# Scores out of the product: fp32 matmuls on the two column halves of TensorE, and a step of two quads

## Chip, cores and metric

The kernel runs on one core of a Trainium2 chip. The metric is the device time in microseconds (us) of one execution, median of the runs given. Engines are called as in the profile: PE is TensorE's matmul, PEld its weight loads, DVE VectorE, ACT ScalarE, POOL GpSimd and SP SyncE, which here only issues DMAs.

## The reference

For each of 2048 batches of 64 rows by 128 (fp32), self attention without a scale, and a residual:

```python
q = jnp.einsum('bmd,de->bme', x, Wq)
k = jnp.einsum('bmd,de->bme', x, Wk)
v = jnp.einsum('bmd,de->bme', x, Wv)
r = jnp.einsum('bmd,de->bme', x, Wr)
scores = jnp.einsum('bme,bne->bmn', q, k)
alphas = jax.nn.softmax(scores, axis=2)
new_e = jnp.einsum('bmn,bne->bme', alphas, v)
return jax.nn.relu(r + new_e)
```

## The kernel before

The 131072 rows of x are cut into 256 quads. A quad is T=4 tiles of 128 rows, so 8 batches; a tile holds two batches, b=0 in rows 0 to 63 and b=1 in rows 64 to 127. Two quads are a chunk (one load of x, one store of y). Two quads are called a pair throughout.

Since q k^T is x (Wq Wk^T) x^T, the two weights are folded once, at the start, into one matrix G, and the scores are x G x^T. G is held as g_hi + g_lo, two fp32r numbers whose sum is nearly the fp32 one. Every fp32 product is made from three fp32r matmuls (hi by hi, hi by lo, lo by hi). For each quad:

- DVE transposes x in blocks (xt, `transpose_x` L367); the layout of the load makes whole tiles of it. POOL rounds it to xt_hi (L431) and takes the rest xt_lo (L433).
- PE projects it: t = G^T xt, 3 matmuls of 512 columns into t_ps (L211 to L213). ACT rounds t into mv_hi (L297) and DVE takes the rest into mv_lo (L359). They stand there beside the rounded Wr and Wv.
- PE's `product` (L228, L229, L232): for each tile 3 matmuls of 384 moving columns with the tile's xt as weights: 128 columns of scores (of which only the two diagonal blocks of 64 are wanted), 128 of r, 128 of v. That is 12 for a quad, in two halves of two tiles (`pair` in the code).
- ACT copies r and v out of PSUM (ev, L304, twice for a quad) and the scores' diagonal blocks (L314, twice). DVE takes the row maximum (L371), POOL subtracts it (L440), ACT exponentiates (L320), DVE sums (L375) and inverts (L381), POOL normalises (p_norm, L447).
- For a pair, PE transposes the probabilities (L241, four fp32 transposes), DVE copies them to p_t (L387), and `attend` (L259) multiplies them with v: 16 fp32 matmuls on quarters of the array, 64 weight rows by 64 weight columns. Quarters off the diagonal need v with its two halves swapped, which SP moves by DMA (v_swapped, L174). DVE adds r (L393), ACT applies relu (L326), SP stores (L161).

Each engine has its order written out in its own `step`, run in a loop over 8 quads, with semaphores between engines. An engine takes its instructions in that order. A step of PE is one quad: it projects quad i+1 and makes the product of quad i; every second step also has the transposes and the attention of the chunk four quads behind. `await_attend` stands ahead of the last product matmul, so the waits for the attention are taken there.

Of the kernel before, what the change touches and what calls it, by code (L numbers as in the profile page):

```python
# [6 lines left out]
def recommender_self_attention(  # L7
# [17 lines left out]
    fp32r = mybir.dt.float32r  # L25
# [5 lines left out]
    P = 128  # L31
    T = 4
    QUADS = B * M // (P * T)
    C = 2
    CHUNKS = QUADS // C
    SLOTS = 4
    U = C * SLOTS
    SC, RC, VC = 0, P, 2 * P
    W3 = 3 * P
    S = 32  # L40
    Q = P // S
    XT_RING, EV_RING = 4, 8

    ROUND_A = 2
    ROUND_Z = (QUADS - 2) // U
# [4 lines left out]
    with ExitStack() as ctx:  # L50
# [11 lines left out]
        ident = sb("ident", [P, P])  # L62
        g_hi = sb("g_hi", [P, D], fp32r)
        g_lo = sb("g_lo", [P, D], fp32r)
        x_in = sb("x_in", [P, SLOTS, C * T * P])
        xt = sb("xt", [P, 2, T * P])
        xt_hi = sb("xt_hi", [P, XT_RING, T * P], fp32r)
        xt_lo = sb("xt_lo", [P, XT_RING, T * P], fp32r)
        mv_hi = sb("mv_hi", [P, 2, T, W3], fp32r)
        mv_lo = sb("mv_lo", [P, 2, T, W3], fp32r)  # L70
        ev = sb("ev", [P, EV_RING, 2, 2, 2, D])
        v_swapped = sb("v_swapped", [P, EV_RING, 2, D])
        scores = sb("scores", [P, 2, T, M])
        shifted = sb("shifted", [P, 2, T, M])
        probs = sb("probs", [P, 2, T, M])
        row_max = sb("row_max", [P, 2, T, 1])
        row_sum = sb("row_sum", [P, 2, T, 1])
        row_inv = sb("row_inv", [P, 2, T, 1])
        warm = sb("warm", [P, 1])
        p_norm = sb("p_norm", [P, 4, T, M])  # L80
        p_t = sb("p_t", [P, 2, C, 2, P])
        y_pre = sb("y_pre", [P, 2, 2, 2 * D])
        y_out = sb("y_out", [P, SLOTS, C, 2, 2, D])

        t_ps = ps("t_ps", [P, 512])
        prod = ps("prod", [P, T, 512])
        pt_ps = ps("pt_ps", [P, 512])
# [3 lines left out]
        rv_loaded = sem("rv_loaded")  # L91
        ident_ready = sem("ident_ready")
        zeros_ready = sem("zeros_ready")
# [7 lines left out]
        x_loaded = [sem(f"x_loaded_{s}") for s in range(SLOTS)]  # L101
        y_stored = [sem(f"y_stored_{s}") for s in range(SLOTS)]
# [5 lines left out]
        t_hi_ready = sem("t_hi_ready")  # L108
        t_lo_ready = sem("t_lo_ready")
        prod_ready = sem("prod_ready")  # L110
        prod_copied = sem("prod_copied")
        scores_copied = sem("scores_copied")
# [8 lines left out]
        v_moved = [sem(f"v_moved_{s}") for s in range(SLOTS)]  # L121
# [6 lines left out]
        def exists(j):  # L128
            return not isinstance(j, int) or 0 <= j < QUADS

        def past(j, n):
            return not isinstance(j, int) or j >= n

        def at(i, k, r, off):

            return i + off, k + (r + off) // U, (r + off) % U

        def run(engine, step, first, end):
            for i in range(first, ROUND_A * U):
                step(i, i // U, i % U)  # L140
            with engine.Fori(ROUND_A, ROUND_Z) as k:
                i = engine.snap(k * U)
                for r in range(U):
                    step(i + r, k, r)
            for i in range(ROUND_Z * U, end):
                step(i, i // U, i % U)

        @block.sync
        def _(sp):
            for n, w in enumerate((Wq, Wk)):  # L150
                sp.dma_start(w_in[:, n, :], w).then_inc(qk_loaded, 16)

            def load(c, s):

                for q in range(Q):
                    sp.dma_start(x_in[q * S:(q + 1) * S, s].rearrange("i (n j) -> i n j", j=S),
                                 x_blocks[c, q]).then_inc(x_loaded[s], 16)

            def store(c, j, s):
                sp.wait_ge(y_ready, j + C)  # L160
                sp.dma_start(out_chunks[c], y_out[:, s].rearrange("p c h e d -> p (c h e) d"))\  # L161
                  .then_inc(y_stored[s], 16)

            def reload(c, j, s):
                sp.wait_ge(xt_ready, j + C)
                load(c + SLOTS, s)

            def swap_v(j, r):


                sp.wait_ge(prod_copied, j * 2 + 2)
                quads = slice(r - 1, r + 1)
                for e in range(2):
                    sp.dma_start(v_swapped[e * M:(e + 1) * M, quads].rearrange("p c h d -> p c (h d)"),  # L174
                                 ev[(1 - e) * M:(2 - e) * M, quads, 1, e].rearrange("p c h d -> p c (h d)"))\
                      .then_inc(v_moved[r // C], 16)

            def step(i, k, r):
                if r % C == 0:
                    j, kj, rj = at(i, k, r, -6)  # L180
                    if exists(j):
                        store(kj * SLOTS + rj // C, j, rj // C)
                    if exists(i) and exists(i + U):
                        reload(k * SLOTS + r // C, i, r // C)
                elif exists(i):
                    swap_v(i, r)

            for c in range(SLOTS):
                load(c, c)
            run(sp, step, 0, QUADS + 6)  # L190
            for s in range(SLOTS):
                sp.wait_ge(y_stored[s], 16 * len(range(s, CHUNKS, SLOTS)))

# [290 lines left out]
```

## Time and profile before

| | |
|---|---|
| time, median of 3 runs | 975.73 us (975.2 to 976.33) |
| profiled execution | 975.83 us, its span 973.8 us |
| PE, PEld, DVE, ACT, POOL busy | 97%, 85%, 82%, 85%, 80% |
| granted clock of TensorE, mean of the span | 0.994 |
| transfers | 168.30 MB, 173 GB/s |

The span runs from the first to the last instruction of the core; what lies outside it is 2.0 us. The busy share of an engine counts the time in which one of its instructions is under way. Since matmuls overlap in the array, PE's rate is read from the starts of its matmuls.

### The profile page before, as it was taken

The numbers are of one execution on the slowest core, as the hardware profiler recorded it, in microseconds if no ns is written. First come the engines' busy times: TensorE is split into PE (matmuls) and PEld (weight loads), VectorE is DVE, ScalarE is ACT, GpSimd is POOL, SyncE is SP. The second block draws the span as 40 slices with busy tenths as digits, with TensorE's granted clock in tenths as the row PEclk, the third lists the DMA queues.
The fourth block names the chain that finished last, engine by engine and source line by source line (L and its number), as shares of the span: only waits on it lengthen the run. The fifth ranks groups of instructions, "written<-read, shape, count | busy, mean of one in ns | idle before, by whom it ended". The sixth has DMA issues, their size and how long they took to land.

```text
span 973.8 us, 30197 instructions
## 1 busy us (share of the span) xinstructions
PE 948.5 (97%) x8452; PEld 827.3 (85%) x8452; DVE 794.1 (82%) x1669; ACT 826.5 (85%) x1796; POOL 778.3 (80%) x1031
## 2 busy tenths in 40 slices
PE   5999999999999999999999999999999999999995
PEld 4888888888888888888888888888888888888884
DVE  4788888888888888888888888888888888888885
ACT  3888888888888888888888888888888888888885
POOL 4888888888888888888888888888888888888883
PEclk9999999999999999999999999999999999999997
DMA  7698888888888888878888888888888888788854
GB/s 119 136 192 173 175 188 175 169 187 179 167 184 179 175 172 187 180 166 181 185 169 177 188 174 170 187 177 167 186 178 174 173 187 178 167 182 184 168 139 122
DMA packets 703057, 168.30 MB, mean 173 GB/s; under 512 B 538688, under 2 KB 703040, under 8 KB 703040
## 3 DMA queue, kind: packets, MB, share of 16 engines
q1 hardware_dynamic: 702752, 167.96, 82.5%
q8 instruction: 8, 0.13, 0.1%
q10 hardware_dynamic: 288, 0.13, 0.0%
q14 instruction: 9, 0.07, 0.0%
HBM read 67.37 MB, written 67.11 MB: 138 GB/s over the span
## 4 chain that ended last, share of the span: by engine, by line
PE 74%; POOL 8%; issue 7%; DVE 6%; ACT 4%; DMA 0%; POOLq 0%; DVEq 0%; ACTq 0%
PE prod L228 14%; PE prod L232 14%; PE prod L229 14%; PE att_ps L259 10%; PE t_ps L211 7%; PE pt_ps L241 6%; PE t_ps L212 5%; PE t_ps L213 5%; POOL xt_lo L433 2%; DVE xt L367 2%; POOL shifted L440 2%; POOL p_norm L447 2%; POOL xt_hi L431 2%; DVE row_sum L375 1%; ACT probs L320 1%
## 5 line engine op out<-in xcount | busy, mean ns | idle before, releaser
L433 POOL TENSOR_TENSOR xt_lo<-xt,xt_hi 128x512 fp32r<-128x512 f32 x256 | 331.8, 1296 | 20.5
L228 PE MATMUL prod<-mv_hi,xt_hi 128*128 128x384 f32 x1024 | 344.9, 337 | 0.6 <-ACT scores L314 0.6
L232 PE MATMUL prod<-mv_hi,xt_lo 128*128 128x384 f32 x1024 | 344.1, 336 | 0.0
L229 PE MATMUL prod<-mv_lo,xt_hi 128*128 128x384 f32 x1024 | 343.1, 335 | 0.0
L304 ACT COPY ev<-prod 128x512 f32<-128x512 f32 x512 | 300.2, 586 | 9.3 <-PE prod L232 2.1
L440 POOL TENSOR_TENSOR shifted<-scores,row_max 128x256 f32<-128x256 f32 x256 | 157.0, 613 | 147.3 <-DVE row_max L371 147.3
L314 ACT COPY scores<-prod 64x256 f32<-64x256 f32 x512 | 188.0, 367 | 84.1 <-PE prod L232 74.1
L393 DVE TENSOR_TENSOR y_pre<-att_ps,ev 128x512 f32<-128x512 f32 x256 | 175.2, 685 | 82.5 <-PE att_ps L259 82.5
L228 PEld LDWEIGHTS prod<-mv_hi,xt_hi 128*128 128x128 f32 x1024 | 192.6, 188 | 22.5 <-issue 10.3
L359 DVE TENSOR_TENSOR mv_lo<-t_ps,mv_hi 128x512 fp32r<-128x512 f32 x256 | 176.9, 691 | 27.9 <-ACT mv_hi L297 27.0
L229 PEld LDWEIGHTS prod<-mv_lo,xt_hi 128*128 128x128 f32 x1024 | 192.6, 188 | 7.5
L232 PEld LDWEIGHTS prod<-mv_hi,xt_lo 128*128 128x128 f32 x1024 | 192.5, 188 | 0.0
L367 DVE STREAM_TRANSPOSE xt<-x_in 128x512 f32<-128x512 f32 x256 | 179.5, 702 | 0.0
L297 ACT CAST mv_hi<-t_ps 128x512 fp32r<-128x512 f32 x256 | 149.5, 584 | 33.2 <-PE t_ps L213 32.8
L326 ACT ACTIVATE y_out<-y_pre 128x512 f32<-128x512 f32 x256 | 163.5, 639 | 5.2 <-DVE y_pre L393 5.2
L431 POOL CAST xt_hi<-xt 128x512 fp32r<-128x512 f32 x256 | 156.6, 612 | 10.1 <-DVE xt L367 10.1
L447 POOL TENSOR_TENSOR p_norm<-probs,row_inv 128x256 f32<-128x256 f32 x256 | 157.5, 615 | 7.2 <-DVE row_inv L381 7.2
L375 DVE TENSOR_REDUCE row_sum<-probs 128x4 f32<-128x256 f32 x256 | 107.2, 419 | 44.0 <-ACT probs L320 43.6
L259 PE MATMUL att_ps<-ev,p_t 64*64 64x128 f32 x2048 | 140.5, 277 | 1.6 <-DVE p_t L387 1.6
L259 PE MATMUL att_ps<-v_swapped,p_t 64*64 64x128 f32 x2048 | 140.5, 277 | 0.0
L259 PEld LDWEIGHTS att_ps<-ev,p_t 64*64 64x64 f32 x2048 | 109.4, 133 | 33.7 <-issue 31.5
L211 PE MATMUL t_ps<-xt_hi,g_hi 128*128 128x512 f32 x256 | 125.5, 490 | 6.2 <-POOL xt_lo L433 4.7
(30 smaller groups left out, 943.2 us busy)
## 6 DMA issues: line engine op xcount, KB each, us to landing
x_in<-in_r_x_dram SPq DMA_DIRECT2D x512, 128.0 KB, 3.2
out_dram<-y_out SPq DMA_DIRECT2D x128, 512.0 KB, 3.2
v_swapped<-ev SPq DMA_DIRECT2D x256, 128.0 KB, 2.4
w_in<-in_L_rec_Wq_dram SPq DMA_DIRECT2D x1, 64.0 KB, 2.1
w_in<-in_L_rec_Wr_dram ACTq DMA_DIRECT2D x1, 64.0 KB, 2.3
w_in<-in_L_rec_Wv_dram ACTq DMA_DIRECT2D x1, 64.0 KB, 3.0
w_in<-in_L_rec_Wk_dram SPq DMA_DIRECT2D x1, 64.0 KB, 2.8
```

The lines of the kernel that those rows point to most:

```text
L211: pe.matmul(t_ps[:], g_hi[:], xh, start=True, stop=False)
L228: pe.matmul(o, xh, mv_hi[:, r % 2, t], start=True, stop=False)
L229: pe.matmul(o, xh, mv_lo[:, r % 2, t], start=False, stop=False)
L232: last = pe.matmul(o, xl, mv_hi[:, r % 2, t], start=False, stop=True)
L259: last = pe.matmul(att_ps[b * M:(b + 1) * M, e, q, h * D:(h + 1) * D], p_t[half, r // C % 2, q, h, b * M:(b + 1) * M], v, start=True, stop ...
L304: act.copy(ev[:, r % EV_RING, :, :, pair].rearrange("p v e d -> p e v d"), prod[:, 2 * pair:2 * pair + 2, RC:W3].rearrange("p e (v d) -> p ...
L314: act.copy(scores[rows, r % 2], prod[rows, :, b * M:(b + 1) * M]).then_inc(scores_copied, 1)
L359: dve.tensor_tensor(mv_lo[:, r % 2, :, SC:SC + P], t_ps[:].rearrange("p (t c) -> p t c", t=T), mv_hi[:, r % 2, :, SC:SC + P], ALU.subtract ...
L367: dve.transpose(xt[:, r % 2], x_in[:, r // C, r % C * T * P:(r % C + 1) * T * P]).then_inc(xt_ready, 1)
L433: pool.tensor_tensor(xt_lo[:, r % XT_RING], xt[:, r % 2], xt_hi[:, r % XT_RING], ALU.subtract).then_inc(xt_lo_ready, 1)
L440: pool.tensor_tensor(shifted[:, r % 2], scores[:, r % 2], row_max[:, r % 2].broadcast_to([P, T, M]), ALU.subtract).then_inc(shift_ready, 1)
L447: pool.tensor_tensor(p_norm[:, r % 4], probs[:, r % 2], row_inv[:, r % 2].broadcast_to([P, T, M]), ALU.mult).then_inc(p_ready, 1)
```

## The change

The scores leave the product, which then has 256 moving columns (r and v) for each matmul. They are made by `score`: for each tile and each batch b of it one fp32 matmul with the batch's 64 columns of xt as weights, over all 128 rows of the array, and the 64 columns of t as moving data. b=0 goes to the column half 0 to 63 and b=1 to 64 to 127, and they write partitions 0 to 63 and 64 to 127 of a bank of its own, s_ps. t is now copied once, as fp32 (`copy_t`), and isn't split. DVE takes maximum and shift directly from PSUM, over a pair at once. The rounding of x goes from POOL to ACT (`round_x`), POOL keeps the rest of x and the normalising. Weights Wr and Wv are rounded once. All orders are rewritten in steps of a pair, the attention follows one pair behind instead of four quads, and the start is rearranged: loads on two queues, the first quad's loads apart, and matmuls on zeros while PE waits.

```diff
-    W3 = 3 * P
...
+            def product(n, r, c, quarters=None):
+                for h in range(2):
+                    if past(n, 1) or c:
+                        pe.wait_ge(prod_copied, (n * C + c) * 2 + h - 1)
+                    elif h == 0:
+                        pe.wait_ge(w_lo_ready, 1)
+                    for e in range(2):
+                        t = 2 * h + e
+                        xh, xl = xt_hi[:, r, c, t * P:(t + 1) * P], xt_lo[:, r, c, t * P:(t + 1) * P]
+                        pe.matmul(prod[:, h, e], xh, w_hi[:], start=True, stop=False)
+                        pe.matmul(prod[:, h, e], xh, w_lo[:], start=False, stop=False)
+                        if quarters and t == T - 1:
+
+                            quarters()
+                        last = pe.matmul(prod[:, h, e], xl, w_hi[:], start=False, stop=True)
+                    last.then_inc(prod_ready, 1)
+
+            def await_score(n):
+                pe.wait_ge(t_copied, n * C + C)
+                if past(n, 1):
+                    pe.wait_ge(shift_ready, n)
+
+            def score(r):
+                for c in range(C):
+                    for t in range(T):
+                        for b in range(2):
+                            rows = slice(t * P + b * M, t * P + (b + 1) * M)
+                            last = pe.matmul(s_ps[b * M:(b + 1) * M, c, t], xt[:, r, c, rows],
+                                             t_sb[:, r % 2, c, rows], start=True, stop=True)
+                            if c == 1 and t == T - 1:
+                                last.then_inc(s_ready, 1)
...
+            def step(n, k, r):
+                scored, attended = exists(n + 1), exists(n - 1)
+
+                def await_quarters():
+                    if scored:
+                        await_score(n + 1)
+                    if attended:
+                        await_attend(*at(n, k, r, -1))
+
+                if scored:
+                    project_t(n + 1, (r + 1) % R, 0)
+                if exists(n) and past(n, 1):
+                    product(n, r, 0)
+                elif not past(n, 0):
+                    product(0, 0, 0)
                 if attended:
...
+                    transpose_p(n - 1, (r - 1) % R)
+                if scored:
+                    project_t(n + 1, (r + 1) % R, 1)
+                if exists(n):
+                    product(n, r, 1, await_quarters)
+                else:
+                    await_quarters()
+                if scored:
+                    score((r + 1) % R)
                 if attended:
...
+                    attend((r - 1) % R)
...
+            def round_x(n, r, c):
+                act.wait_ge(xt_ready, n * C + c + 1)
+                if past(n, R):
+                    act.wait_ge(prod_ready, ((n - R) * C + c) * 2 + 2)
+                act.copy(xt_hi[:, r, c], xt[:, r, c]).then_inc(xt_hi_ready, 1)
+
+            def copy_t(n, r, c):
+                act.wait_ge(t_ready, n * C + c + 1)
+                if past(n, 2):
+                    act.wait_ge(s_ready, n * 2 - 2)
+                act.copy(t_sb[:, r % 2, c], t_ps[:]).then_inc(t_copied, 1)
...
+            def step(n, k, r):
+                if exists(n):
+                    maximum(n, r)
+                    shift(n, r)
+                if exists(n + 2):
+                    transpose_x(*at(n, k, r, 2), 0)
+                    transpose_x(*at(n, k, r, 2), 1)
+                if exists(n - 2):
+                    add_residual(n - 2, (r - 2) % R, 0)
+                    add_residual(n - 2, (r - 2) % R, 1)
+                if exists(n - 1):
+                    copy_pt(n - 1, (r - 1) % R)
+                if exists(n):
+                    sums(n, r)
+                    inverses(n, r)
```

The order of PE's instructions around the attention, in the loop. Before (the last two product matmuls, the waits between them, the first quarters of the attention):

```order
L228 MATMUL prod<-mv_hi,xt_hi 128x384
L229 MATMUL prod<-mv_lo,xt_hi 128x384
L248 REGISTER_ALU
L249 ISA [waits pt_copied]
L232 MATMUL prod<-mv_hi,xt_lo 128x384 [waits y_added,v_moved_2]
L259 MATMUL att_ps<-ev,p_t 64x128 x2
L259 MATMUL att_ps<-v_swapped,p_t 64x128 x2
```

and PE at the same place now:

```order
L234 MATMUL prod<-w_hi,xt_hi 128x256
L235 MATMUL prod<-w_lo,xt_hi 128x256
L259 ISA [waits pt_copied,shift_ready,t_copied]
L261 REGISTER_ALU [waits v_moved_3]
L239 MATMUL prod<-w_hi,xt_lo 128x256 [waits y_added]
L252 MATMUL s_ps<-t_sb,xt 64x64 x16
L269 MATMUL att_ps<-ev,p_t 64x128 x2
L269 MATMUL att_ps<-v_swapped,p_t 64x128 x2
```

Sixteen score matmuls now stand between product and attention, and the wait ahead of the last product matmul is also for ACT's copy of the projection (t_copied) that PE finished twelve matmuls earlier.

ACT's order before, one quad (rounding of t, relu, the copies out of the product and of the scores, the exponential):

```order
L297 CAST mv_hi<-t_ps 128x4x128
L326 ACTIVATE y_out<-y_pre 128x2x2x128
L304 COPY ev<-prod 128x2x2x128
L314 COPY scores<-prod 64x256 x2
L304 COPY ev<-prod 128x2x2x128
L320 ACTIVATE probs<-shifted 128x256
```

and ACT's order now, one pair:

```order
L337 COPY t_sb<-t_ps 128x512
L350 ACTIVATE probs<-shifted 128x512
L331 CAST xt_hi<-xt 128x512
L343 COPY ev<-prod 128x2x2x128 x2
L337 COPY t_sb<-t_ps 128x512
L331 CAST xt_hi<-xt 128x512
L343 COPY ev<-prod 128x2x2x128 x2
L356 ACTIVATE y_out<-y_pre 128x2x2x128 x2
```

The score copies are gone, the two roundings of x have come, and four instructions stand between the two copies of t.

## Rows read from the trace of the kernel before

**Rows 1.** Page, busy time by engine (share of the span), and instructions

```profile
PE 948.5 (97%) x8452; PEld 827.3 (85%) x8452; DVE 794.1 (82%) x1669; ACT 826.5 (85%) x1796; POOL 778.3 (80%) x1031
```

**Rows 2.** Windows, 111 to 911 us: busy by engine, clock, DMA share

```profile
111.00:911.00 800.00, 797.08 (x7141) 697.27 (x7140) 668.51 (x1409) 696.78 (x1517) 658.09 (x868) 1.00 0.85 177
```

**Rows 3.** Source L259, 111 to 911 us: durations in ns, first and last start

```profile
L259 PE MATMUL att_ps<-ev,p_t x1728: 269/269/320, 113.4 to 904.5; 64*64 64x128 f32 x192
```

**Rows 4.** Timeline of PE around the transposes: start, duration (us), line

```profile
499.94 0.33 PE L228 MATMUL prod<-mv_hi,xt_hi 128*128 128x384 f32 x1
...
501.33 0.34 PE L232 MATMUL prod<-mv_hi,xt_lo 128*128 128x384 f32 x1
501.50 0.60 PE L241 MATMUL pt_ps<-ident,p_norm 128*128 128x128 f32 x4
501.86 0.48 PE L211 MATMUL t_ps<-xt_hi,g_hi 128*128 128x512 f32 x1
502.17 0.40 PE L212 MATMUL t_ps<-xt_hi,g_lo 128*128 128x512 f32 x1
502.41 0.40 PE L213 MATMUL t_ps<-xt_lo,g_hi 128*128 128x512 f32 x1
```

**Rows 5.** Timeline of PE around the attention of one pair

```profile
504.61 0.34 PE L232 MATMUL prod<-mv_hi,xt_lo 128*128 128x384 f32 x1
504.88 0.33 PE L259 MATMUL att_ps<-ev,p_t 64*64 64x128 f32 x2
504.89 0.33 PE L259 MATMUL att_ps<-v_swapped,p_t 64*64 64x128 f32 x2
505.04 0.28 PE L259 MATMUL att_ps<-ev,p_t 64*64 64x128 f32 x2
...
505.70 0.28 PE L259 MATMUL att_ps<-ev,p_t 64*64 64x128 f32 x2
505.71 0.28 PE L259 MATMUL att_ps<-v_swapped,p_t 64*64 64x128 f32 x2
505.92 0.50 PE L211 MATMUL t_ps<-xt_hi,g_hi 128*128 128x512 f32 x1
506.25 0.40 PE L212 MATMUL t_ps<-xt_hi,g_lo 128*128 128x512 f32 x1
506.49 0.39 PE L213 MATMUL t_ps<-xt_lo,g_hi 128*128 128x512 f32 x1
```

**Rows 6.** Waits: who waited for whom, us in total, times, longest

```profile
PEld pt_ps L241 <- POOL p_norm L447: 30.4, 95, 3.4
```

**Rows 7.** Timeline of PE's weight loads behind the transposes

```profile
501.83 0.19 PEld L211 LDWEIGHTS t_ps<-xt_hi,g_hi 128*128 128x128 f32 x1
501.94 0.19 PEld L212 LDWEIGHTS t_ps<-xt_hi,g_lo 128*128 128x128 f32 x1
```

**Rows 8.** Lines of ACT: count, busy us, mean ns, idle before

```profile
L304 ACT COPY ev<-prod 128x512 f32<-128x512 f32 x512 | 300.2, 586 | 9.3 <-PE prod L232 2.1 <-issue 0.2
L314 ACT COPY scores<-prod 64x256 f32<-64x256 f32 x512 | 188.0, 367 | 84.1 <-PE prod L232 74.1
L326 ACT ACTIVATE y_out<-y_pre 128x512 f32<-128x512 f32 x256 | 163.5, 639 | 5.2 <-DVE y_pre L393 5.2
```

**Rows 9.** Timeline of ACT behind a projection

```profile
506.99 0.59 ACT L297 CAST mv_hi<-t_ps 128x512 fp32r<-128x512 f32 x1 [0.20 <-PE t_ps L213]
507.48 0.63 ACT L326 ACTIVATE y_out<-y_pre 128x512 f32<-128x512 f32 x1
```

**Rows 10.** Lines of DVE and POOL

```profile
L433 POOL TENSOR_TENSOR xt_lo<-xt,xt_hi 128x512 fp32r<-128x512 f32 x256 | 331.8, 1296 | 20.5
...
L367 DVE STREAM_TRANSPOSE xt<-x_in 128x512 f32<-128x512 f32 x256 | 179.5, 702 | 0.0
L359 DVE TENSOR_TENSOR mv_lo<-t_ps,mv_hi 128x512 fp32r<-128x512 f32 x256 | 176.9, 691 | 27.9 <-ACT mv_hi L297 27.0
...
L447 POOL TENSOR_TENSOR p_norm<-probs,row_inv 128x256 f32<-128x256 f32 x256 | 157.5, 615 | 7.2 <-DVE row_inv L381 7.2
```

**Rows 11.** Timeline of PE at the start

```profile
10.68 0.79 PE L211 MATMUL t_ps<-xt_hi,g_hi 128*128 128x512 f32 x1 [4.70 <-POOL xt_lo L433]
```

**Rows 12.** Timeline of DVE, the copy ahead of the attention of rows 5

```profile
502.44 0.68 DVE L387 COPY p_t<-pt_ps 128x512 f32<-128x512 f32 x1
```

More of the change, by code:

```diff
@@ L138, in run @@
         def run(engine, step, first, end):
-            for i in range(first, ROUND_A * U):
-                step(i, i // U, i % U)
+            for n in range(first, ROUND_A * R):
+                step(n, n // R, n % R)
             with engine.Fori(ROUND_A, ROUND_Z) as k:
[L142 to L146, printed above, removed]
+                n = engine.snap(k * R)
+                for r in range(R):
+                    step(n + r, k, r)
@@ L148, in _, with load @@
+            for n in range(ROUND_Z * R, end):
+                step(n, n // R, n % R)
         @block.sync
         def _(sp):
[L150 to L153 removed]
+            sp.dma_start(w_in[:, 0, :], Wq).then_inc(qk_loaded, 16)
+            def load(n, r):
                 for q in range(Q):
[L156 to L157 removed]
@@ L178, in step @@
[L178 to L190, printed above, removed]
@@ L194, in _, with keep_warm @@
+            load_quad(0, range(2), x_first)
+            load_quad(1, range(Q), x_loaded[0])
+            for n in range(1, R):
+                load(n, n)
+            run(sp, step, -2, PAIRS + 2)
+            for s in range(R):
+                sp.wait_ge(y_stored[s], 16 * len(range(s, PAIRS, R)))
         @block.tensor
         def _(pe):
+            def keep_warm(n):
+                for _ in range(n):
+                    pe.matmul(att_ps[:, 0, 0, 0:P], warm[:], warm[:], start=True, stop=True)
@@ new lines, in await_attend, with attend @@
+            def await_attend(n, k, r):
+                pe.wait_ge(pt_copied, n + 1)
+                pe.wait_ge(v_moved[r], k * 32 + 32)
+                if past(n, 1):
+                    pe.wait_ge(y_added, n * C)
+            def attend(r):
+                for c in range(C):
+                    for h in range(2):
+                        for e, b in QUARTERS:
+                            half = slice(e * M, (e + 1) * M)
+                            v = ev[half, r, c, 1, e, h] if e == b else v_swapped[half, r, c, h]
+                            last = pe.matmul(att_ps[b * M:(b + 1) * M, e, c, h * D:(h + 1) * D],
+                                             p_t[half, r % 2, c, h, b * M:(b + 1) * M], v, start=True, stop=True)
+                            if c == 1 and h == 1:
+                                last.then_inc(att_ready, 1)
@@ L329, in step @@
[L329 to L341 removed]
+            act.wait_ge(rv_loaded, 32)
@@ L460, in _, with rest_of_x, normalise @@
-            run(pool, step, -3, QUADS + 2)
+            def rest_of_x(n, r, c):
+                pool.wait_ge(xt_hi_ready, n * C + c + 1)
+                pool.tensor_tensor(xt_lo[:, r, c], xt[:, r, c], xt_hi[:, r, c], ALU.subtract).then_inc(xt_lo_ready, 1)
+            def normalise(n, r):
+                pool.wait_ge(inv_ready, n + 1)
+                if past(n, 2):
+                    pool.wait_ge(pt_ready, n - 1)
+                for c in range(C):
+                    last = pool.tensor_tensor(p_norm[:, r % 2, c], probs[:, r % 2, c],
+                                              row_inv[:, r % 2, c].broadcast_to([P, T, M]), ALU.mult)
+                last.then_inc(p_ready, 1)
```

448 lines of the change are left out of this document (192 added, 256 removed).

## The prediction

> **What bounds the kernel now.** I read the busy shares first [rows 1]: TensorE is busy 97% of the span, the next engine (ScalarE) 85%. Busy alone is no proof, so next comes the long middle stretch [rows 2]: 797 of 800 us busy, granted clock 1.00 (the 2.4 GHz level), DMA share 0.85. The unit of work is a pair of quads. The attention matmuls of 108 pairs start between 113.4 and 904.5 us [rows 3]; from the first start of the first to the first start of the last (0.7 us before the last row) there are 107 steps, so a pair takes 7.386 us. All 128 pairs at that pace are 945.4 us of the 973.8 us span; 28.4 us are filling, draining and stalls there.
>
> Then the matmuls in order of time, because a matmul's duration contains its pipeline and only the distance between starts costs time. Eight product matmuls of 384 columns later the clock of starts has moved from 499.94 to 501.33 us: 0.174 us each, or 0.452 ns a column. The projections of 512 columns stand 0.24 us apart; transposes leave 0.36 us for four [rows 4]. The attention block is 32 recorded matmuls, since each fp32 matmul is recorded twice. Four start together (two rows of x2, 0.01 us apart), one for each quarter of the array, and from 505.04 to 505.70 us six more sets start, 0.11 us apart [rows 5]. That is 128 columns at two cycles of 2.4 GHz each (0.107) and about 0.002 more. The first set takes 0.16, so 0.05 more: its weight load, which nothing hides. Around it lie two losses: 504.61 to 504.88 is 0.27, not 0.174, and 505.70 to 505.92 is 0.22, not 0.11. So about 0.10 us goes each time the array changes between whole and quarters, and the load behind it is exposed.
>
> PE has only one wait of size for another engine: its loads wait 30.4 us in all for the normalised probabilities from POOL [rows 6]. So TensorE's own sequence sets the pace, and the change must be counted there, then checked against ScalarE.
>
> **The change on TensorE, per pair.**
> - The product keeps its 24 matmuls but each goes from 384 to 256 columns. At the same ns a column that is 0.116 instead of 0.174: 24 x 0.058 = 1.39 us saved. This size is not in the trace. Below it could go to 0.107 (256 at one column a cycle), above it stays at 0.174 if something fixed holds it. The loads of 128 weight columns don't seem to hold it, as two of them start 0.11 apart, at 501.83 and 501.94 [rows 7], and 0.174 and 0.24 for 384 and 512 columns [rows 4] are near proportion. I take 0.116, being nearest to these.
> - The scores are 16 fp32 matmuls, 32 recorded, each with 64 weights columns over all 128 rows and 64 moving columns; b=0 and b=1 use the two column halves. An attention set streams 128 columns in 0.107 us, so 64 should stream in 0.053, and with the same 0.002 on top 0.056. If the halves run together, 16 steps cost 0.90 us. If a set costs as much as an attention set whatever its length, 16 x 0.109 = 1.75. I take 0.90: the attention rows show quarters that share rows of the array (e=0 with b=0 and b=1) streaming together, and the set of 0.16 leaves room for one load of 0.053, not for two in a row.
> - One more change of the array's shape: whole to halves, halves to quarters, quarters to whole where there were two changes. 0.10 + 0.05 for the exposed 64 columns = 0.15 us added [rows 5].
> - The wait for probabilities goes: DVE and ScalarE now make them a whole product earlier, and POOL loses the shift and the rounding. 30.4 us over 128 pairs is 0.24 us of idle loads; part of it a load queue has anyway, so I count 0.14 saved (bounds 0 and 0.24).
> - Projections (6), transposes (4) and attention (0.87 plus its load) stay.
>
> Sum: 7.386 - 1.39 + 0.90 + 0.15 - 0.14 = 6.91 us.
>
> **What it meets on the other engines.** ScalarE loses the four score copies (0.367 each), gets two rounding copies of x, and has one exponential of 512 elements for two of 256 [rows 8]. For these, SBUF to SBUF, I take the 0.64 of y_out. Eleven instructions: six of 0.586 and five of 0.64, 6.7 us by durations. But followers start before the end: 506.99 to 507.48 is 0.49 for a 0.59 copy [rows 9], so 11 x 0.1 comes off: 5.6 us of 6.9. It fits, but its order matters. After the score block PE waits, ahead of the last product matmul, for the copy of the second projection. Call P the end of that projection's stream. ScalarE starts 0.50 after the third projection matmul starts (506.49 to 506.99) [rows 5, 9], that is P + 0.26, and is done at P + 0.85. The last product matmul is due at P + 11 x 0.116 = P + 1.28. So the wait is hidden by 0.4 us, as long as ScalarE is free at P + 0.26: between its two copies of t stand exp, rounding and two product copies, 2.5 us at their spacings with the copy itself, while PE puts product (1.39), transposes (0.44) and projection (0.7) there: 2.5. It is just on time. I add 0.04 us for jitter: **6.95 us a pair**.
>
> VectorE loses two subtractions (0.69) and gets shift and maximum from PSUM. Taking each 512-wide pass at the 0.69 of the subtraction or 0.70 of the transposition [rows 10]: max, shift, two transpositions, two residual sums, p_t, the sums and the inverse are below 6.0 us (eight times 0.7 and a short one); POOL has two passes of 1.30 and two of 0.6: 3.8 us. Both are covered. Probabilities are due a product later than they come, so that chain has over 2 us to spare. The queue of SyncE has the same transfers in a pair; the share of the DMA engines rises from 0.85 to 0.85 x 7.39/6.95 = 0.90. The v swap behind it is due only a step later.
>
> **Start and end.** The first projection starts at 10.68 us [rows 11]. Split loads, rounding on ScalarE and xt_lo of the first quad on VectorE (0.69 instead of POOL's 1.30) should bring it some 2 us forward; the warming matmuls cost nothing, PE being idle there. I leave the drain as it is (bounds: 3 us less, as the work runs half a pair less behind; 3 more).
>
> Span: 973.8 - 128 x 0.436 - 2 = 916.0. The profiled execution took 975.83 us, 2.0 more than its span and within 0.1 of the median of 975.73. Prediction 918 us.
>
> **The rivals.**
> 1. *Handing over (slower).* In the old kernel the 16 fp32 matmuls were queued long ahead. Now 33 matmuls (last product, scores, attention) stand behind a wait that ends at about P + 0.9. Ideal end of attention is P + 1.39 + 0.15 + 0.90 + 0.15 + 0.87 = P + 3.46. The trace bounds the price of one only loosely: p_t is ready at 502.44 + 0.68 = 503.12 and the last of 17 has started by 505.71, so at most 0.15 us each [rows 5, 12]; below, the 0.055 at which a quarter of a pair of sets is worked off (0.22 / 4), as the queue kept up with it. The point of no gain is where attention ends 0.436 later, (3.90 - 0.9 - 0.11)/33 = 0.088 us each. At 0.11: 8.13 us a pair, 1069 us. Chance 0.07. For it: nothing else in the program issues so densely. Against it: the product matmuls keep to 0.174 with the load and wait instructions between them, without sign of strain. In the Trainium skill, "TensorE: Matmul & The Clock Gate", section "Wait — 56ns, not 53.3ns?", the sequencer may spend about 62 ns on a MATMUL. If that is for each recorded one, an estimate is 0.124 for each fp32 matmul, 8.6 us a pair and some 1127 us; if for each of the program, 33 x 0.062 = 2.05 us stays hidden. No row decides it.
> 2. *Halves don't overlap (slower).* Each score step 0.109 instead of 0.056: +0.85, 7.80 us a pair, 1027 us. For it: here both halves load all 128 rows. Against it: the first attention set above. It decides once a step is over 0.083. Chance 0.06.
> 3. *ScalarE late.* If its instructions don't overlap as they do now (each starts only after the last has ended), the four between the copies of t bring 0.1 to 0.13 each and PE stalls before its last product matmul: +0.22 when half of them do, 7.17 us, 946 us; all of them 7.40 and about 975, no change. For it: just on time above, and each has a new wait ahead of it. Chance 0.17, of which 0.03 for no change.
> 4. The forecast, 0.70.
>
> Faster 0.84, within 0.2% 0.03 (about what a measurement of this kernel can tell from no change), slower 0.13. The range: below, the product at 0.107 (24 x 0.009 = 0.21 less, half taken) or the whole 0.24 of the wait, and a shorter drain: 6.86 us, 902 us. Above, the half case of rival 3, with a little for the start: 950. Outside it lie both slower rivals and the worst of the third.
>
> **What would show it.** Product starts 0.116 apart; score starts in sets of two every 0.056; gaps of 0.10 on both sides of it; attention as before; no wait of PE for p_norm; the last product matmul directly behind its neighbour. A gap there names rival 3, with ScalarE's copy of t ending late; sets of score or attention matmuls further apart than 0.056 and 0.109 while nothing is waited for name rival 1; only the score sets at about 0.11 name rival 2. PE should stay near 97% busy, ScalarE rise little, POOL fall to some 55%. The prediction is wrong if the product spacing doesn't shrink with its columns.

## The result, and the profile after

| | before | after |
|---|---|---|
| time, median, same chip | 976.03 us (975.2 to 976.67, 4 runs) | 923.48 us (923.06 to 925.75, 4 runs) |
| span of the profiled execution | 973.8 us | 923.9 us |
| a pair, from the starts of the attention | 7.386 us | 7.006 us |
| span less 128 pairs | 28.4 us | 27.1 us |

The ratio is 0.9467, with a 95% interval of 0.9449 to 0.9484: 5.3% faster. Forecast were 918 us and a range of 902 to 950.

The page, busy time by engine (beside [rows 1]):

```profile
PE 906.3 (98%) x12568; PEld 816.6 (88%) x12568; DVE 672.6 (73%) x1155; ACT 724.5 (78%) x1413; POOL 474.8 (51%) x518
```

The window of the middle stretch (beside [rows 2]) and the attention's matmuls in it, with their first and last start (beside [rows 3]):

```profile
111.00:911.00 800.00, 800.00 (x11189) 721.81 (x11188) 597.50 (x1027) 642.31 (x1255) 420.70 (x454) 1.00 0.87 184
```

```profile
L269 PE MATMUL att_ps<-ev,p_t x1824: 269/269/320, 115.9 to 908.4; 64*64 64x128 f32 x183
```

1824 is 114 pairs of 16. The first start of the last pair is 0.8 us before the last row, so 113 steps take 791.7 us: 7.006 each. TensorE has not a moment without work in this stretch, at the 2.4 GHz level. So it still sets the pace, as in the forecast, and what it does in a pair is read from the timeline of PE (start, duration, both in us; beside [rows 4, 5]):

```profile
503.45 0.28 PE L234 MATMUL prod<-w_hi,xt_hi 128*128 128x256 f32 x1
503.57 0.28 PE L235 MATMUL prod<-w_lo,xt_hi 128*128 128x256 f32 x1
503.69 0.28 PE L239 MATMUL prod<-w_hi,xt_lo 128*128 128x256 f32 x1
...
504.40 0.28 PE L239 MATMUL prod<-w_hi,xt_lo 128*128 128x256 f32 x1
504.52 0.60 PE L280 MATMUL pt_ps<-ident,p_norm 128*128 128x128 f32 x4
504.88 0.48 PE L221 MATMUL t_ps<-xt_hi,g_hi 128*128 128x512 f32 x1
```

From 503.45 to 504.40 are eight steps, 0.119 us each. The transposes follow 0.12 behind the last of them: nobody is waited for. The score block and what lies on both sides of it, a pair earlier:

```profile
499.97 0.28 PE L239 MATMUL prod<-w_hi,xt_lo 128*128 128x256 f32 x1
500.18 1.15 PE L252 MATMUL s_ps<-t_sb,xt 128*64 128x64 f32 x32
501.26 0.33 PE L269 MATMUL att_ps<-ev,p_t 64*64 64x128 f32 x2
...
502.09 0.28 PE L269 MATMUL att_ps<-v_swapped,p_t 64*64 64x128 f32 x2
502.30 0.50 PE L221 MATMUL t_ps<-xt_hi,g_hi 128*128 128x512 f32 x1
```

Score start to attention start is 1.08 us. At either end the array changes its shape (whole, halves, quarters): product to score takes 0.21, attention to projection (502.09 to 502.30) again 0.21. If the score block begins like the attention (0.05 more for the first load) and ends as it begins (some 0.15 for the last step), 15 steps of 0.058 are left, each two recorded matmuls, one in each column half.

ScalarE has time now. Its timeline from one projection to the next last product matmul (beside [rows 9]):

```profile
503.37 0.59 ACT L337 COPY t_sb<-t_ps 128x512 f32<-128x512 f32 x1 [1.38 <-PE t_ps L223]
503.85 0.64 ACT L350 ACTIVATE probs<-shifted 128x512 f32<-128x512 f32 x1
504.38 0.61 ACT L331 CAST xt_hi<-xt 128x512 fp32r<-128x512 f32 x1
504.89 1.07 ACT L343 COPY ev<-prod 128x512 f32<-128x512 f32 x2
505.86 0.59 ACT L337 COPY t_sb<-t_ps 128x512 f32<-128x512 f32 x1
```

The second copy of t ends at 506.45; the last product matmul starts at 506.98, directly behind its neighbour (506.86). That is 0.53 us, less what the handing over from ScalarE to TensorE takes (0.05 or 0.24 us, see t_copy_late_2 below). So the copy is hidden by 0.3 to 0.5 us, and it is the tightest place in the pair.

At the start (beside [rows 11]) the first projection begins at 7.27 us instead of 10.68. Later, ahead of the first attention, PE stands still. Timelines of PE and of SP's queue:

```profile
7.27 0.77 PE L221 MATMUL t_ps<-xt_hi,g_hi 128*128 128x512 f32 x1
...
28.46 0.55 PE L239 MATMUL prod<-w_hi,xt_lo 128*128 128x256 f32 x1 [4.70 <-DMA v_swapped<-ev]
28.94 1.98 PE L252 MATMUL s_ps<-t_sb,xt 128*64 128x64 f32 x32
```

```profile
4.33 20.64 SPq L154 DMA_DIRECT2D x_in<-in_r_x_dram x24
25.02 1.49 SPq L171 DMA_DIRECT2D v_swapped<-ev x2
```

The swap of the first pair's v is issued only at 25.02, behind 24 issues of loads in the same queue. Behind the 4.7 us in which TensorE did nothing its granted clock is 0.50 (from 29 to 33 us), which is the 1.2 GHz level: this score block takes 1.98 us instead of 1.15.

### The profile page after: what moved, and what is told of

The parts are those of the page before. It is cut to its first block, busy times and chain, and to the rows that moved or that the text cites. A ratio compares the mean times of both kernels' runs of the same rounds, so it can differ in the third digit from the quotient of the medians.

```text
span 923.9 us, 35614 instructions
## 1 busy us (share of the span) xinstructions
PE 906.3 (98%) x12568; PEld 816.6 (88%) x12568; DVE 672.6 (73%) x1155; ACT 724.5 (78%) x1413; POOL 474.8 (51%) x518
## 4 chain that ended last, share of the span: by engine, by line
PE 96%; SPq 3%; DMA 1%; ACT 0%; issue 0%; DVE 0%
PE s_ps L252 15%; PE att_ps L269 14%; PE prod L234 13%; PE prod L239 13%; PE prod L235 13%; PE t_ps L221 9%; PE t_ps L223 6%; PE t_ps L222 6%; PE pt_ps L280 6%; SPq L154 2%; DMA v_swapped<-ev 1%; SPq L160 0%; SPq L171 0%; ACT y_out L356 0%; DVE y_pre L434 0%
## 5 line engine op out<-in xcount | busy, mean ns | idle before, releaser
L239 PE MATMUL prod<-w_hi,xt_lo 128*128 128x256 f32 x1024 | 288.8, 282 | 4.7 <-DMA v_swapped<-ev 4.7
L337 ACT COPY t_sb<-t_ps 128x512 f32<-128x512 f32 x256 | 150.4, 587 | 178.9 <-PE t_ps L223 178.9
L234 PE MATMUL prod<-w_hi,xt_hi 128*128 128x256 f32 x1024 | 289.4, 283 | 0.0
L235 PE MATMUL prod<-w_lo,xt_hi 128*128 128x256 f32 x1024 | 288.5, 282 | 0.0
L234 PEld LDWEIGHTS prod<-w_hi,xt_hi 128*128 128x128 f32 x1024 | 193.8, 189 | 23.0 <-ACT ev L343 0.4
L235 PEld LDWEIGHTS prod<-w_lo,xt_hi 128*128 128x128 f32 x1024 | 194.0, 189 | 6.3
L239 PEld LDWEIGHTS prod<-w_hi,xt_lo 128*128 128x128 f32 x1024 | 194.5, 190 | 4.9 <-issue 4.9
L331 ACT CAST xt_hi<-xt 128x512 fp32r<-128x512 f32 x256 | 157.9, 617 | 2.7 <-DVE xt L401 2.7
L252 PE MATMUL s_ps<-t_sb,xt 128*64 128x64 f32 x4096 | 148.3, 226 | 1.4 <-ACT t_sb L337 1.4
L252 PEld LDWEIGHTS s_ps<-t_sb,xt 128*64 128x64 f32 x4096 | 130.5, 138 | 18.8 <-ACT t_sb L337 1.8
```

The costliest lines, as they stand in the source:

```text
L234: pe.matmul(prod[:, h, e], xh, w_hi[:], start=True, stop=False)
L235: pe.matmul(prod[:, h, e], xh, w_lo[:], start=False, stop=False)
L239: last = pe.matmul(prod[:, h, e], xl, w_hi[:], start=False, stop=True)
L252: last = pe.matmul(s_ps[b * M:(b + 1) * M, c, t], xt[:, r, c, rows], t_sb[:, r % 2, c, rows], start=True, stop=True)
L331: act.copy(xt_hi[:, r, c], xt[:, r, c]).then_inc(xt_hi_ready, 1)
```

## The experiments

Each ratio is to the kernel before, run beside it. The kernels came in four groups of runs: the changed kernel; the next four; then four; then best_candidate, round_late and after_again. The period is read as above, from the starts of the attention, and is good to 0.005 us. product_192, product_128 and old_order_256 leave a part of the work out: their output is not the reference's, and they serve only to be measured.

| kernel | us | ratio (95%) | period |
|---|---|---|---|
| changed kernel | 923.48 | 0.9467 (0.9449 to 0.9484) | 7.006 |
| serial_halves | 1016.4 | 1.0417 (1.04 to 1.0435) | 7.759 |
| product_192 | 904.42 | 0.9268 (0.9252 to 0.9283) | 6.865 |
| product_128 | 901.76 | 0.9242 (0.9223 to 0.926) | 6.839 |
| old_order_256 | 925.5 | 0.9487 (0.9471 to 0.9503) | 7.007 |
| t_copy_late_1 | 950.51 | 0.9739 (0.9723 to 0.9754) | 7.240 |
| t_copy_late_2 | 1037.5 | 1.0632 (1.0615 to 1.0649) | 7.941 |
| swap_first | 920.13 | 0.9433 (0.942 to 0.9446) | 7.006 |
| transpose_first | 965.25 | 0.9886 (0.9871 to 0.9902) | 7.356 |
| best_candidate | 914.64 | 0.937 (0.9357 to 0.9383) | 6.958 |
| round_late | 925.69 | 0.948 (0.9467 to 0.9492) | 7.058 |
| after_again | 919.82 | 0.9422 (0.9408 to 0.9437) | 6.993 |

**Do the column halves work at the same time?** serial_halves runs all scores of b=0 first, then all of b=1:

```diff
-                for c in range(C):
-                    for t in range(T):
-                        for b in range(2):
+                for b in range(2):
+                    for c in range(C):
+                        for t in range(T):
```

> All score matmuls of b=0 are issued before those of b=1, so neighbours use the same column half. Theory (the halves run together and a set of two costs 0.058 us): 32 recorded matmuls one after another, 32 x 0.058 instead of 16 x 0.058, +0.93 us a pair, 119 us more: about 1043 us. Rival (each recorded matmul costs its handing over, about 0.029 us, and the halves don't matter): no change, 923 us.

Score and attention of one pair:

```profile
508.03 1.90 PE L252 MATMUL s_ps<-t_sb,xt 128*64 128x64 f32 x32
509.86 0.33 PE L269 MATMUL att_ps<-ev,p_t 64*64 64x128 f32 x2
```

1.90 instead of 1.15 us: 0.75 more, and the period rises by just that (7.759 - 7.006). The same matmuls with the same operands, only in another order, so the alternation of the halves is worth 0.75 us a pair, or 93 us between the two times. The expectation had put the loss at 0.93, as 16 steps of 0.058. In the trace the recorded matmuls of one half do start 0.058 us apart (eleven steps from 508.136 to 508.777), so an fp32 matmul costs 0.117 us, twice the alternating one. What is missing of the 0.93 lies where the order goes over from one half to the other: between 508.77 and 508.96 three times two recorded matmuls start together, within 0.006 us of each other, and 3 x 0.058 is 0.17.

**What holds the product at 0.119?** The same 24 matmuls with fewer columns (v is then computed in part or, with 128, not at all):

```diff
+                W = 192 if past(n, 1) else 2 * P      # 128 in product_128
...
-                        pe.matmul(prod[:, h, e], xh, w_hi[:], ...)
+                        pe.matmul(prod[:, h, e, 0:W], xh, w_hi[:, 0:W], ...)
...
```

> The product computes 192 of its 256 columns from pair 1 on (64 columns of v stay what the first pair left, so the output is not the reference's). Theory L: the load of 128 weight columns is the floor at about 0.119 us, and nothing changes: 7.01 us a pair, 923 us. Theory S: the stream of columns sets it, 192 x 0.452 ns = 0.087 us, 24 x 0.032 = 0.78 us less a pair: about 824 us, or where another engine stops it.

> As product_192 with 128 columns (v is left out from pair 1 on). Theory L: still about 0.11 to 0.12 us for each matmul and 7.0 us a pair, 905 to 923 us. Theory S: 0.058 us each, down to what the loads or ScalarE (5.6 us a pair) allow, below 800 us.

PE's timeline in product_128 (first and last of ten steps):

```profile
503.67 0.27 PE L236 MATMUL prod<-w_lo,xt_hi 128*128 128x128 f32 x1
...
504.78 0.28 PE L240 MATMUL prod<-w_hi,xt_lo 128*128 128x128 f32 x1
```

and in product_192:

```profile
505.25 0.27 PE L236 MATMUL prod<-w_lo,xt_hi 128*128 128x192 f32 x1
...
506.37 0.28 PE L240 MATMUL prod<-w_hi,xt_lo 128*128 128x192 f32 x1
```

Ten steps take 1.11 and 1.12 us: 0.111 with 128 columns and with 192. So there is a floor of 0.111 us that the columns don't set (at 0.452 ns a column 192 would take 0.087). It is the spacing at which the loads of 128 columns stood in the kernel before [rows 7]; that the loads are what sets it is likely from this, but no run varies them. Going from 256 to 192 columns gains 0.141 us a pair and from 192 to 128 only 0.026. Of the 24 x 0.008 = 0.19 us in the spacing not all arrives, as in both kernels the loads now wait for ScalarE's copies of the product (28.0 and 29.1 us, 112 times each). Theory L was right in kind, but neither expectation had the time: the floor is lower than the 0.119 it named, and 904.42 and 901.76 us lie below its 923 and its 905. At 256 the 0.119 lies above this floor and above the 0.116 in proportion to 384 columns. The two seem not simply to replace one another where they are close; what the last 0.003 us is was not settled.

**Is it enough to take the scores out?** old_order_256 is the kernel before with a product of 256 columns (r and v), all else in its order. No scores are computed; the softmax works on product columns instead.

```diff
-                    o = prod[:, t, 0:W3]
+                    o = prod[:, t, RC:W3]
...
-                    pe.matmul(o, xh, mv_hi[:, r % 2, t], ...)
+                    pe.matmul(o, xh, mv_hi[:, r % 2, t, RC:W3], ...)
...
-                    act.copy(scores[rows, r % 2], prod[rows, :, b * M:(b + 1) * M]).then_inc(scores_copied, 1)
+                    act.copy(scores[rows, r % 2], prod[rows, :, RC + b * M:RC + (b + 1) * M]).then_inc(scores_copied, 1)
```

> The kernel before, with its product narrowed to r and v; the scores are left out and the softmax works on columns of r in their place, all other instructions as they were. PE then needs 7.39 - 24 x 0.055 = 6.07 us a pair. Theory: the old shares of the other engines are the next limit, ScalarE first (spacings 4 x 0.48 + 4 x 0.39 + 2 x 0.48 + 2 x 0.53 + 2 x 0.32 = 6.1 us and waits between): 6.3 to 6.7 us a pair, 835 to 885 us, with PE waiting for ScalarE or POOL. Rival: PE stays the limit at 6.07, about 805 us.

The window 111 to 811 us (PE, PEld, DVE, ACT, POOL), and PE's waits in 111 to 911 us:

```profile
111.00:811.00 700.00, 612.01 (x6597) 535.04 (x6597) 620.86 (x1300) 635.72 (x1400) 605.99 (x801) 1.00 0.89 187
```

```profile
PE pt_ps L241 <- POOL p_norm L447: 100.8, 115, 1.0
PEld pt_ps L241 <- POOL p_norm L447: 124.0, 115, 1.2
```

My expectation fell: 925.5 us, no better than the changed kernel, although TensorE computes no scores. It is busy 612 of 700 us and its loads wait 1.08 us in each pair for the probabilities. In the order of before, that wait was 0.24 us [rows 6] because TensorE was slow itself. No other engine is full either: the most that one is busy is ScalarE's 636 of 700. What takes the time is a ring. These are pieces of the chain of work that ended last (start, duration, both in us):

```profile
504.23 0.66 PE pt_ps L241 x4
...
505.70 0.60 ACT mv_hi L297
...
506.93 0.70 DVE xt L367
...
508.06 0.61 POOL shifted L440
...
510.57 0.62 POOL p_norm L447
...
511.23 0.66 PE pt_ps L241 x4
```

From transposes to transposes it goes once through PE, ACT, DVE and POOL, each in its written order, and takes 7.00 us. So in the old order the narrower product alone meets a second bound at 7.00 us a pair, which by chance is as long as TensorE's own work in the changed kernel.

How the old order would do with the new scores in it was not tried. An estimate: TensorE needs 7.007 - 1.08 = 5.93 us there, and with the score block's 1.08 some 7.0, as much as the ring. So it is not shown that the other parts of the change (softmax from PSUM over a pair, rounding on ScalarE, one copy of t, the attention placed a whole product later) were needed for this time, nor how much each of them gives. They did take the wait away.

**How tight is the second copy of t, and what does a matmul cost to hand over?** In t_copy_late_1 ScalarE rounds x ahead of that copy; in t_copy_late_2 one copy of the product stands ahead of it too.

```diff
+                if exists(n + 2):
+                    round_x(n + 2, (r + 2) % R, 1)
                 if exists(n + 1):
                     copy_t(n + 1, (r + 1) % R, 1)
-                if exists(n + 2):
-                    round_x(n + 2, (r + 2) % R, 1)
                 if exists(n):
                     copy_prod(n, r, 1, 0)             # in t_copy_late_2 this too goes ahead of copy_t
                     copy_prod(n, r, 1, 1)
```

> ScalarE rounds x ahead of its second copy of t, so the copy that the last product matmul waits for ends about 0.5 us later, at about the time that this matmul is due. Theory (margin of the wait 0.4 to 0.5 us, fp32 matmuls handed over at no more than 0.056 us each): 0.1 to 0.3 us more a pair, 936 to 962 us. Rival (handing over costs over 0.088 us for each fp32 matmul): scores and attention spread out, over 0.9 us more a pair, above 1040 us. Rival (margin is larger): 923 us.

> The second copy of t stands behind the first product copy of the second quad, which ends only after PE has half of that product: the copy is some 1.0 us later than in the changed kernel. Theory: +0.6 to 0.8 us a pair, about 1000 to 1025 us, and the score sets behind the wait still start every 0.058 us. Rival (handing over): score and attention sets spread out, another 0.9 us or more a pair, above 1120 us.

PE's timeline in t_copy_late_1, from the last product matmul but one to the attention:

```profile
504.92 0.28 PE L235 MATMUL prod<-w_lo,xt_hi 128*128 128x256 f32 x1
505.11 0.38 PE L239 MATMUL prod<-w_hi,xt_lo 128*128 128x256 f32 x1
505.42 1.15 PE L252 MATMUL s_ps<-t_sb,xt 128*64 128x64 f32 x32
506.50 0.33 PE L269 MATMUL att_ps<-ev,p_t 64*64 64x128 f32 x2
```

and in t_copy_late_2 the last product matmul and the scores:

```profile
503.20 0.35 PE L239 MATMUL prod<-w_hi,xt_lo 128*128 128x256 f32 x1 [0.83 <-ACT t_sb L337]
503.48 1.15 PE L252 MATMUL s_ps<-t_sb,xt 128*64 128x64 f32 x32
```

with this line of ScalarE's timeline ahead of it:

```profile
502.37 0.59 ACT L337 COPY t_sb<-t_ps 128x512 f32<-128x512 f32 x1
```

The last set of the attention in this pair, and the same copy and matmul in the next pair:

```profile
505.39 0.28 PE L269 MATMUL att_ps<-v_swapped,p_t 64*64 64x128 f32 x2
```

```profile
510.35 0.59 ACT L337 COPY t_sb<-t_ps 128x512 f32<-128x512 f32 x1
```

```profile
510.99 0.38 PE L239 MATMUL prod<-w_hi,xt_lo 128*128 128x256 f32 x1 [0.57 <-ACT t_sb L337]
```

The first moves the copy back by one instruction (0.5 us). In the pair shown the last product matmul comes 0.07 late and the scores another 0.10 behind it (0.31 instead of 0.21); over all pairs the matmul is 0.07 late in one half of them and some 0.26 in the other, and the period rises by 0.234. So 0.5 us is all the margin there was, as expected.

The second adds 0.935 us, more than the 0.6 to 0.8 expected, and 1037.5 us lies outside the 1000 to 1025. In the pair shown the copy ends at 502.96 and the matmul that waits for it starts 0.24 later; in the next pair it starts 0.05 later (510.94 to 510.99). Both distances come about equally often, in this kernel and in t_copy_late_1. Where it is 0.24, PE's sequencer has two more instructions, another wait among them, between this wait and the matmul. Then it is 0.28 to 0.31 to the scores instead of 0.21. But the score block still takes 1.15, and its start to the attention's 1.08 in both kernels. The two instructions of the sequencer behind the wait are recorded at 503.00 and 503.09, after the copy's end, so I take it that the fp32 matmuls behind them were not handed over in advance either. The last product matmul and the 32 fp32 matmuls of scores and attention have then all started within 505.39 - 502.96 = 2.43 us of the copy's end. So handing over one costs at most 2.43 / 33 = 0.074 us, under the 0.088 at which the change would have gained nothing. At a late release TensorE pays 0.1 to 0.3 us once, not a price for each matmul.

**The start.** swap_first lets SP issue the first swaps ahead of the reloads of x:

```diff
+                early = not past(n, 1)
+                if early and exists(n):
+                    swap_v(n, r)
                 if exists(n + 2) and exists(n + 2 + R):
                     reload(n + 2 + R, (r + 2) % R)
-                if exists(n):
+                if exists(n) and not early:
                     swap_v(n, r)
```

> SyncE issues the v swap of the first pair ahead of that step's reload of x; nothing else changes. Theory: the stall of 4.7 us ahead of the first attention goes, and with it the fall of the clock behind it: 4 to 6 us less than the changed kernel. Rival (the first attention is held by something else that late): no change.

> The changed kernel itself, as a control beside the two above on the same chip: 923.5 us, within 2 us of that.

The longest wait of PE in the first 60 us, in the changed kernel, in after_again, and in swap_first:

```profile
PE prod L239 <- DMA v_swapped<-ev: 4.7, 1, 4.7
```

```profile
PE prod L239 <- DMA v_swapped<-ev: 2.6, 1, 2.6
```

```profile
PE prod L242 <- DMA v_swapped<-ev: 1.2, 1, 1.2
```

swap_first is 3.3 us faster than the changed kernel in its first runs, which I took for the gain of the edit. Then the changed kernel itself, run again with best_candidate, gave 919.82 (about the same as swap_first, and 3.7 us off what I expected of it), with a stall of 2.6 us and a granted clock of 1.00 behind it. So the same program differs by some microseconds between two occasions, and a gain of 3 us read across them can't be claimed: against after_again swap_first has gained nothing in time. Its span less 128 periods is 21.1 us and that of after_again 22.8, but its period is 0.013 us longer, which takes the 1.7 us away again. The expectation, 4 to 6 us less and no stall, missed on both counts. What stands: the wait for the swap is there in all three, and shortest where SP issues it sooner.

**A better order?** transpose_first moves the transposes of the probabilities from between the two products to the beginning of PE's step, right behind the attention, since the projection there has an exposed load anyway.

```diff
+                if attended:
+                    transpose_p(n - 1, (r - 1) % R)
                 # then projection, product, projection, product, scores, attention
-                if attended:
-                    transpose_p(n - 1, (r - 1) % R)
```

> The probabilities are transposed directly behind the attention, ahead of the first projection. The exposed load behind the change from quarters to whole is then that of a transpose (0.056 us) instead of an fp32r one (0.10 us): 0.05 us less a pair, 6 us less than the changed kernel. Rival (the probabilities are not there yet): 0.2 us or more a pair slower.

The waits of PE's loads in 111 to 911 us, and its timeline between the projection and the second product:

```profile
PEld prod L234 <- ACT ev L343: 63.0, 109, 0.6
```

```profile
504.76 0.39 PE L223 MATMUL t_ps<-xt_lo,g_hi 128*128 128x512 f32 x1
505.30 0.38 PE L234 MATMUL prod<-w_hi,xt_hi 128*128 128x256 f32 x1
```

0.54 us instead of 0.23: the probabilities were there in time, but the second product now waits for the room that ScalarE's copies of the first have yet to make. The transposes in the middle had hidden that. The expected 0.05 us of gain turned into 0.35 us of loss, in the size of the rival but by another wait than the one it named. best_candidate answers it: ScalarE copies the product before it rounds x (and SP has the order of swap_first):

```diff
                 exponentials(n, r)
-                round_x(n + 2, (r + 2) % R, 0)
                 copy_prod(n, r, 0, 0)
                 copy_prod(n, r, 0, 1)
                 copy_t(n + 1, (r + 1) % R, 1)
+                round_x(n + 2, (r + 2) % R, 0)
                 round_x(n + 2, (r + 2) % R, 1)
...
```

GpSimd likewise normalises before it takes the first rest of x (what `...` leaves out, with the orders of SP and TensorE above). round_late has these orders, but the transposes in the middle.

> The changed kernel with the swap of the first pairs ahead of SP's loads, the transposes of the probabilities at the head of TensorE's step, and on ScalarE the copies of the first product columns ahead of both roundings of x, so that the wait that the kernel with only the transposes moved showed (0.6 us a pair for the copy of the first product) has less ahead of it. Nothing is left out. Theory: the period falls from 7.006 to 6.96 us, because the transposes now cover the way between attention and product; with the start as in the kernel with the swap first, 920.1 - 6 = about 914 us. Rival: the copies of the product or the second copy of t still come 0.1 to 0.2 us late in every pair, since there is nothing of TensorE's between the two products any more that waits for nobody: 933 to 946 us.

> Control for the one above: the same order on ScalarE and GpSimd and the swap first, but the transposes between the two products as in the changed kernel. Nothing is left out. If the transposes in the middle cover ScalarE, its order does not matter here and the time is that of the kernel with only the swap first, 920 us (period 7.006). If moving the first rounding of x behind the copies makes something late (the second projection's input, or the second copy of t), the period rises by that, 0.05 to 0.3 us, and the time to 926 to 958 us.

Waits of PE's loads in round_late, 111 to 911 us:

```profile
PEld t_ps L224 <- POOL xt_lo L477: 26.5, 113, 0.3
```

best_candidate, the window, and its attention matmuls from 113 to 811 us (100 pairs, 0.8 off the end: 99 steps of 6.958):

```profile
111.00:911.00 800.00, 793.53 (x11182) 720.29 (x11174) 587.72 (x1026) 651.25 (x1253) 414.41 (x454) 1.00 0.89 185
```

```profile
L272 PE MATMUL att_ps<-ev,p_t x1600: 269/269/320, 117.1 to 806.8; 64*64 64x128 f32 x178
```

914.64 us, the forecast of 914, with 0.048 us less a pair than the changed kernel in its own run and 0.035 less than after_again. It ran side by side with after_again's 919.82: 5.2 us or 0.6% less, intervals apart. round_late shows that the order of ScalarE and GpSimd alone costs: 925.69, as PE's loads then wait for xt_lo 0.23 us in every pair. In the changed kernel they stood idle 0.17 us at the same place, three times in four for xt_lo and else for nobody, so only the rest is the loss; from attention to projection it is 0.27 us instead of 0.20. Only together do the two moves pay. Which of the three orders moved (ScalarE's, GpSimd's, SP's) matters how much was not separated. This is the fastest kernel here that computes everything, 6.3% faster than before.

## Why the prediction came out as it did

**What bounds it: right.** TensorE 98% busy (97 forecast), and no moment without work in the loop.

**Product: right in kind, mis-sized.** 24 x (0.174 - 0.116) = 1.39 saved was the term; the spacing is 0.119, so 1.32: 0.07 us less a pair. "The loads don't seem to hold it" was half wrong. The floor of 0.111 (product_128, product_192), at which the loads too stand, is close under 0.116, and close to it the columns no longer count in proportion.

**Scores and one more change of shape, +0.90 and +0.15: right, 0.03 low.** From the last product matmul to the attention it is 1.29 us (499.97 to 501.26), 1.17 without the product's own step of 0.119; before it was 0.27 less 0.174, 0.10. So 1.07 to 1.08 came in, against 1.05. The steps of 0.058 instead of 0.056 are that difference. Rival 2 (halves in turn) has fallen by serial_halves: in turn a matmul costs 0.117 us, close to the 0.109 that it named, and the pair 0.75 more.

**The wait for the probabilities, -0.14: right, and underrated.** The transposes follow at 0.12. But the forecast took it for a small thing of 0.24 us. old_order_256 shows that in the old order it grows to 1.08 as soon as the product is quicker; the wait was the edge of a second bound at 7.00 us a pair, of which the forecast has no word. How much of the gain hangs on its being moved away is not shown.

**Sum.** 6.91 + 0.07 + 0.03 is 7.01 by the corrected terms and 7.006 was measured; 6.95 was forecast. The forecast had 0.04 added for jitter, of which the loop shows none. So product and scores were together taken 0.10 too cheap, and that the forecast came within 0.056 is in part luck. Over 128 pairs the 0.056 is 7.2 us, and 0.7 came on top at the ends: a span of 923.9 for 916.0. The median is only 5.5 us over the forecast, since the profiled execution, at 925.75, was the longest of the four; that too is luck.

**ScalarE: right.** The margin of 0.4 us for the second copy of t is in the timeline: 0.53 us, less 0.05 or 0.24 for the handing over, which the forecast had left out. t_copy_late_1 shows that half a microsecond uses it up. Rival 3, the likeliest of the three, did not happen since followers on ScalarE still start 0.1 before the end of the one ahead (503.37, 503.85, 504.38). ScalarE's busy share fell, from 85 to 78%, where I wrote that it would rise a little; POOL came to 51% (55 forecast), the DMA share to 0.87 (0.90).

**Handing over (rival 1): fallen.** The late release of t_copy_late_2 puts the price at 0.074 us or less for each fp32 matmul; 0.088 was its point of no gain. The Trainium skill, "TensorE: Matmul & The Clock Gate", section "Wait — 56ns, not 53.3ns?", has about 62 ns on a MATMUL where decoding by the hardware is off. Taken for each recorded one that is an estimate of 0.124 for an fp32 matmul, and this run contradicts it; taken for each matmul of the program, 0.062 lies under the bound of 0.074, and no run here decides it.

**Start and end: the sum near, the steps wrong.** The first projection came 3.4 us sooner, not 2. But the new order gave up to 4.7 us to a stall for the first swap of v, which I had not looked for: I wrote that the swap "is due only a step later", true in the loop, where SP's queue is short, and not behind the 24 issues at the start. In all 27.1 us instead of 26.4; after_again, with a shorter stall and its clock not lowered, has 22.8.

## What to carry to other kernels

A small wait on a slow engine may be the edge of a second bound: before making the first engine quicker, ask what the chain behind that wait can do by itself; in the old order a TensorE with 1.3 us a pair less to do waited 1.1 us. Small fp32 matmuls on half the array are cheap if consecutive ones go to different halves, and cost twice if not. When an instruction block is moved, look at what it covered where it stood, for the transposes gained 0.05 us a pair in their new place only once ScalarE's and GpSimd's orders followed; alone, the move lost 0.35.

## What the runs showed of the hardware

- Back-to-back fp32r matmuls with a new load of 128 columns each: 0.111 us with 128 or 192 moving columns, 0.119 with 256, 0.174 with 384. Shortening the stream under 192 columns gave 0.001 us each.
- fp32 matmuls of 64 columns over all 128 rows: 0.058 us each when neighbours go to different column halves, 0.117 on the same half (serial_halves).
- From the end of ScalarE's copy to the start of the matmul that waits for it: 0.05 us in half of the pairs and 0.24 in the other half, where two more instructions of the sequencer lie between. The first block behind it starts 0.07 to 0.10 late; the densest block of matmuls behind that isn't stretched.
- The same program took 923.48 us on one occasion and 919.82 on another, while the kernel before gave 976.03 and 975.99 beside it. The two profiled spans, 923.9 and 917.9, differ by 4.3 us at the ends, where the first has a stall of 4.7 us and its clock at the 1.2 GHz level until 33 us, and the second a stall of 2.6 us and a granted clock of 1.00, and by 1.7 us in the period, 7.006 and 6.993. Why stall and period differ is open; it bounds what can be read from kernels of different occasions to some 0.4%.
